# Another order of the pair chunks and of the gathers around them, and the tanh's bias added in ScalarE's activation

### What is the reference?

```
e  = eight embedding rows per sample, 1024 wide           # gathered by ids
xn = e[:, [2, 3]]                                         # the "not" fields
iv = e with fields 2, 3 replaced by tanh(relu(xn @ Wn1 + bn1) @ Wn2 + bn2)
and: pairs (0,1), (2,3):  relu([iv_a, iv_b] @ Wa1 + ba1) @ Wa2 + ba2
or:  pair  (4,5):         relu([iv_a, iv_b] @ Wo1 + bo1) @ Wo2 + bo2
z  = (sum of the three + iv of the fields in no pair) / count
h  = relu([z, dense] @ W_top1 + b_top1);  h = relu(h @ W_top2 + b_top2);  y = h @ W_top3
```

### What was edited?

The pair chunks get another order: eight and-chunks of the first output half, the first four of them gone through once for pair 0 and then again for pair 1; after them one and-chunk of the second output half and two or-chunks in turn. The pairs are listed pair by pair, so side i waits for slots 0 to i. The gathers, the turns of the slots, the side splits and the sums are placed anew, and the tanh's bias, before an addition by VectorE, is given to ScalarE's activation, which reads PSUM.

```diff
@@ -68,9 +68,13 @@
 
 
 
-PAIR_ORDER = [(0, kk, n) for kk, n in [(0, 0), (0, 1), (1, 0), (1, 1), (0, 2), (1, 2), (2, 0), (2, 1),
-                                       (2, 2), (3, 2), (3, 0), (0, 3), (3, 1), (1, 3), (2, 3), (3, 3)]]
-PAIR_ORDER += [(1, kk, n) for kk in range(KC) for n in range(4)]
+PAIR_ORDER = [(0, kks + kk, n) for kks in (0, KC // 2) for n in range(2) for kk in range(KC // 2)]
+AND_LAST = [(1, kk, n) for kk in range(KC) for n in range(2)]
+OR_BOTH = [(half, kk, n) for half in range(2) for n in (2, 3) for kk in range(KC)]
+for i, chunk_of_and in enumerate(AND_LAST):
+    PAIR_ORDER += [chunk_of_and] + OR_BOTH[2 * i:2 * i + 2]
+
+BY_PAIR = KC
 
 
 def pair_acc(half, n):
@@ -119,9 +123,9 @@
     6: [("hid", 0, 0), ("hid", 1, 0)],
     9: [("hid", 0, 1), ("hid", 1, 1)],
     13: [("tanh", 0, 0), ("tanh", 1, 0)],
-    19: [("tanh", 0, 1), ("tanh", 1, 1)],
-    36: [("and", 0, 0)],
-    37: [("or", 0, 0)],
+    C_PAIR + 2: [("tanh", 0, 1), ("tanh", 1, 1)],
+    33: [("and", 0, 0)],
+    39: [("or", 0, 0)],
     52: [("and", 0, 1)],
     53: [("or", 0, 1)],
     61: [("z", 0, 0)],
@@ -142,12 +146,8 @@
 WEIGHTS_FIRST = (61,)
 
 
-SIDES_AT = {15: [(0, 0), (2, 0), (1, 0), (3, 0)], 18: [(4, 0)],
-            19: [(0, 1), (2, 1)], 20: [(1, 1), (3, 1)], 21: [(4, 1)], 23: [(5, 0)], 28: [(5, 1)]}
-
-
-SIDE_LIST = (0, 2, 1, 3, 4, 5)
-SLOTS_BY_SIDE = {0: 2, 2: 2, 1: 4, 3: 4, 4: 5, 5: 6}
+SIDES_AT = {15: [(0, 0), (1, 0)], 16: [(2, 0)], 17: [(3, 0)], 18: [(0, 1), (2, 1)], 19: [(1, 1), (3, 1)],
+            23: [(4, 0)], 24: [(4, 1)], 27: [(5, 0)], 29: [(5, 1)]}
 
 
 
@@ -178,12 +178,12 @@
 
 EVAC = [("acc", A_PAIR), ("acc", A_PAIR + 1), ("sum", 0), ("acc", A_PAIR + 3), ("acc", A_PAIR + 4), ("sum", 1)]
 EVAC_NO = {step: n for n, step in enumerate(EVAC)}
-EVAC_AT = {32: (8, 9), 46: (11, 12)}
+EVAC_AT = {25: (8, 9), 46: (11, 12)}
 
 
 COPIES_AT = {4: [("hid", 0, 0), ("hid", 1, 0)], 8: [("hid", 0, 1), ("hid", 1, 1)],
              12: [("tanh", 0, 0), ("tanh", 1, 0)], 16: [("tanh", 0, 1), ("tanh", 1, 1)],
-             32: [("or", 0, 0)], 48: [("or", 0, 1)],
+             36: [("or", 0, 0)], 48: [("or", 0, 1)],
              60: [("z", 0, 0)], 64: [("z", 0, 1), ("z", 0, 2)], 68: [("top", 0, 0), ("top", 0, 1)]}
 COPIES = [t for at in sorted(COPIES_AT) for t in COPIES_AT[at]]
 COPY_NO = {t: n for n, t in enumerate(COPIES)}
@@ -192,8 +192,8 @@
             ("or", 0, 0): 10, ("or", 0, 1): 13,
             ("z", 0, 0): A_Z, ("z", 0, 1): A_Z + 1, ("z", 0, 2): A_Z + 1, ("top", 0, 0): A_T1, ("top", 0, 1): A_T1}
 
-RELU_AND_AT = {32: 0, 46: 1}
-SUM_AND_AT = {33: 0, 47: 1}
+RELU_AND_AT = {25: 0, 46: 1}
+SUM_AND_AT = {26: 0, 47: 1}
 
 ROW_TURNS = [t for t in TURNS if t[0] != "not"]
 ROW_NO = {t: n for n, t in enumerate(ROW_TURNS)}
@@ -201,15 +201,16 @@
 AND_ACC = {8: ("and", 0, 0), 11: ("and", 0, 1)}
 
 
-BIASED = [t for t in TURNS if t[0] in ("hid", "tanh", "or")]
+BIASED = [t for t in TURNS if t[0] in ("hid", "or")]
 BIASED_NO = {t: n for n, t in enumerate(BIASED)}
+TANH_NO = {t: n for n, t in enumerate(t for t in TURNS if t[0] == "tanh")}
 BIASES = {"hid": 0, "tanh": 1, "or": 2}
 
 
 
 SLOTS = F - 1
 ALL_SLOTS = SLOTS + NOTS
-REST_AT = {10: 0, 11: 1, 16: 2, 17: 3, 22: 4, 28: SLOTS, 40: SLOTS + 1, 41: 5, 44: 6}
+REST_AT = {10: 0, 11: 1, 20: 2, 21: 3, 22: SLOTS, 30: SLOTS + 1, 34: 4, 37: 5, 40: 6}
 REST_NO = {slot: n for n, slot in enumerate(REST_AT.values())}
 INDEX_SIDES_AT = 3
 LOAD_SIDE_AT = range(5, 5 + SIDES)
@@ -223,7 +224,7 @@
 Q = P // LANE
 QUARTER = H // Q
 GROUPS = ROWS // LANE
-SLOT_AT = {7: 0, 8: 1, 12: 2, 14: 3, 18: 4, 23: 5, 26: 6}
+SLOT_AT = {7: 0, 8: 1, 16: 2, 17: 3, 23: 4, 26: 5, 31: 6}
 
 
 I_IDS, I_FIELDS, I_BASE, I_IOTA, I_GROUP = (F * i for i in range(5))
@@ -359,6 +360,8 @@
             kind, i, half = turn
             if turn in BIASED_NO:
                 eng.wait_ge(biased, BIASED_NO[turn] + 1)
+            elif kind == "tanh":
+                eng.wait_ge(tanh_written, TANH_NO[turn] + 1)
             elif kind == "z":
                 eng.wait_ge(z_added, half + 1)
             else:
@@ -370,7 +373,7 @@
             kind, i, half = split
             if kind == "side":
 
-                eng.wait_ge(slot_turned, SLOTS_BY_SIDE[i])
+                eng.wait_ge(slot_turned, i + 1)
                 eng.wait_ge(tanh_written, NOTS * (half + 1))
             elif kind in ("hid", "or"):
                 eng.wait_ge(biased, BIASED_NO[split] + 1)
@@ -382,7 +385,7 @@
         def split_source(split, bases):
             kind, i, half = split
             if kind == "side":
-                return by_block(iv_flat[:, bass.ds(bases[SIDE_LIST.index(i)] * H, H)])[:, half * HT:(half + 1) * HT]
+                return by_block(iv_flat[:, bass.ds(bases[i] * H, H)])[:, half * HT:(half + 1) * HT]
             first, n = span(split)
             if kind == "z":
                 return z_sum[:, first:first + n]
@@ -443,12 +446,12 @@
                     pool.wait_ge(turned, TURN_NO["not", NOTS - 1, 1] + 1)
                 elif slot == 2:
                     pool.wait_ge(x_lo, SPLIT_NO["hid", NOTS - 1, 1] + 1)
+                elif slot == 3:
+                    pool.wait_ge(tanh_written, NOTS)
                 elif slot == 4:
-                    pool.wait_ge(tanh_written, NOTS)
-                elif slot == 5:
-                    pool.wait_ge(biased, BIASED_NO["tanh", NOTS - 1, 1] + 1)
+                    pool.wait_ge(tanh_written, 2 * NOTS)
                 elif slot == 6:
-                    pool.wait_ge(x_lo, SPLIT_NO["side", 5, 0] + 1)
+                    pool.wait_ge(x_lo, SPLIT_NO["side", 4, 0] + 1)
                 for g in range(GROUPS):
                     nc.gpsimd.indirect_dma_start(
                         iv[:, slot, g * QUARTER:(g + 1) * QUARTER], None, quarters,
@@ -536,8 +539,20 @@
                               [((("not", "hid")[layer], s), kk, a0 + 2 * half + s, kk == 0, kk == KC - 1)
                                for s in range(NOTS)])
 
-            opened = set()
+            for pair in range(2):
+                if pair == 1:
+                    for t in TURNS_AT[C_PAIR + 2]:
+                        turn(t)
+                for i, (half, kk, n) in enumerate(PAIR_ORDER[:BY_PAIR]):
+                    if pair == 0:
+                        pe.wait_ge(w_lo, C_PAIR + i + 1)
+                    mm = products(C_PAIR + i, ("side", 2 * pair + n), kk, A_PAIR + pair, i == 0, False)
+                    if pair == 1:
+                        mm.then_inc(chunk_done, 1)
+            opened = {A_PAIR}
             for i, (half, kk, n) in enumerate(PAIR_ORDER):
+                if i < BY_PAIR:
+                    continue
                 c, a, side = C_PAIR + i, A_PAIR + pair_acc(half, n), n % 2
                 first, last = a not in opened, c == acc_last_chunk(a)
                 opened.add(a)
@@ -629,9 +644,16 @@
             def turn_read(t):
                 kind, i, half = t
                 if kind == "tanh":
-                    act.wait_ge(biased, BIASED_NO[t] + 1)
-                    rows = by_block(iv[:, SLOTS + i, :])[:, half * HT:(half + 1) * HT]
-                    nc.scalar.activation(rows, rows, ACT.Tanh).then_inc(tanh_written, 1)
+                    n = TURN_NO[t]
+                    act.wait_ge(turned, n + 1)
+                    act.wait_ge(bias_in, 16)
+                    for j in range(HT):
+                        k = half * HT + j
+                        ins = nc.scalar.activation(
+                            by_block(iv[:, SLOTS + i, :])[:, k],
+                            psum[:, turn_bank(n), j * P:(j + 1) * P].rearrange("p (g l) -> p g l", l=LANE), ACT.Tanh,
+                            bias=bias_sb[:, BIASES["tanh"], k:k + 1])
+                    ins.then_inc(tanh_written, 1)
                 else:
                     split(t)
 
@@ -803,14 +825,11 @@
                 dve.wait_ge(turned, n + 1)
                 if BIASED_NO[t] == 0:
                     dve.wait_ge(bias_in, 16)
-                if kind == "tanh":
-                    rows = by_block(iv[:, SLOTS + i, :])[:, half * HT:(half + 1) * HT]
-                else:
-                    if t != ("hid", i, 0):
-
-                        dve.wait_ge(x_lo, SPLIT_NO[("hid", i, half - 1) if kind == "hid" else ("or", 0, 0) if half
-                                                   else ("hid", 0, 1)] + 1)
-                    rows = turned_sum[:, i, :].rearrange("p (k g l) -> p k g l", g=GROUPS, l=LANE)
+                if t != ("hid", i, 0):
+
+                    dve.wait_ge(x_lo, SPLIT_NO[("hid", i, half - 1) if kind == "hid" else ("or", 0, 0) if half
+                                               else ("hid", 0, 1)] + 1)
+                rows = turned_sum[:, i, :].rearrange("p (k g l) -> p k g l", g=GROUPS, l=LANE)
                 column = bias_sb[:, BIASES[kind], half * HT:(half + 1) * HT]
                 V.tensor_tensor(rows, psum[:, turn_bank(n), :].rearrange("p (k g l) -> p k g l", g=GROUPS, l=LANE),
```

(2 more changed lines are left out.)

### What did one profiled run look like?

How to read it: one execution, slowest core, us unless ns; L and a number is a source line. 1 busy time by engine, 2 the same in 40 slices (tenths; PEclk the granted TensorE clock), 3 DMA queues, 4 the chain that set the end, 5 groups by cost and what they waited for, 6 DMA issues and landing times.

```text
span 187.3 us, 2153 instructions; the slowest of 8 cores (181.1 to 187.3 us)
## 1 busy us (share of the span) xinstructions
PE 163.6 (87%) x702; PEld 127.5 (68%) x702; DVE 138.1 (74%) x183; ACT 97.4 (52%) x124; POOL 39.8 (21%) x36
## 2 busy tenths in 40 slices
PE   6759999999997589999995059999999999969894
PEld 3238788887885358888763047888888888847562
DVE  4954789968807899769780498787978797989803
ACT  3343773528403892388195123646553775687520
POOL 1810685004870830052074000000000000000000
PEclk9999999999999859999999756999999999999999
DMA  4999999985884589957768367988799779996000
GB/s 65 212 246 308 324 344 306 311 300 135 279 217 99 220 208 323 313 162 192 233 207 231 109 186 215 277 303 262 213 262 305 220 200 308 307 311 222 0 0 4
DMA packets 12515, 41.87 MB, mean 223 GB/s; under 512 B 2100, under 2 KB 2375, under 8 KB 12504
## 3 DMA queue, kind: packets, MB, share of 16 engines
q1 hardware_dynamic: 10840, 37.01, 64.5%
q0 software_dynamic: 1664, 4.72, 9.5%
HBM read 41.72 MB, written 0.00 MB: 223 GB/s over the span
## 4 chain that ended last, share of the span: by engine, by line
PE 27%; DMA 24%; DVE 17%; issue 13%; POOL 11%; ACT 5%; POOLq 1%; DVEq 0%; ACTq 0%
PE psum L503 24%; POOL iv L453 11%; DMA iv<-in_table,quarter_idx 10%; DVE w_hl L761 9%; DMA w_raw<-in_weights 8%; DMA not_rows<-in_table,idx 4%; ACT w_hl L599 3%; PE psum L479 2%; DVE iv L831 1%; DVE x_hl L778 1%; ACT x_hl L613 1%; DVE not_rows L852 1%; DMA small_i<-in_small 1%; POOLq L239 1%; DVE iv L815 1%
## 5 line engine op out<-in xcount | busy, mean ns | idle before, releaser
L503 PE MATMUL psum<-w_hl,x_hl 128*128 128x512 f32 x600 | 147.5, 404 | 14.4 <-DVE x_hl L778 9.6
L503 PEld LDWEIGHTS psum<-w_hl,x_hl 128*128 128x128 f32 x600 | 114.6, 194 | 42.1 <-DVE x_hl L778 10.7
L761 DVE TENSOR_TENSOR w_hl<-w_raw,w_hl 128x1024 fp32r<-128x1024 f32 x69 | 82.8, 1220 | 12.2 <-ACT w_hl L599 11.5
L599 ACT ACTIVATE w_hl<-w_raw 128x1024 fp32r<-128x1024 f32 x69 | 70.9, 1052 | 29.3 <-PE psum L503 16.6
L453 POOL DMA_INDIRECT iv<-in_table,quarter_idx x28 | 34.6, 1236 | 56.4 <-DVE iv L815 14.1
L831 DVE STREAM_TRANSPOSE iv<-iv 128x1024 f32<-128x1024 f32 x7 | 8.7, 1241 | 15.1 <-DMA iv<-in_table,quarter_idx 9.5
L625 ACT ACTIVATE row_buf<-psum 128x512 f32<-128x512 f32 (+1 forms) x15 | 7.4, 533 | 10.5 <-PE psum L503 10.5
L613 ACT ACTIVATE x_hl<-iv 128x512 fp32r x12 | 7.1, 620 | 10.5 <-DVE iv L831 10.3
L778 DVE TENSOR_TENSOR x_hl<-psum,x_hl 128x256 fp32r<-128x256 f32 (+1 forms) x10 | 5.0, 528 | 8.3 <-ACT x_hl L613 8.2
L778 DVE TENSOR_TENSOR x_hl<-iv,x_hl 128x512 fp32r<-128x512 f32 x12 | 7.9, 690 | 3.7 <-ACT x_hl L613 3.7
L479 PE MATMUL psum<-ident,row_buf 128*128 128x128 f32 x60 | 8.6, 276 | 2.2 <-ACT row_buf L625 2.2
(11 more groups left out here) (67 smaller groups left out, 35.9 us busy)
## 6 DMA issues: line engine op xcount, KB each, us to landing
w_raw<-in_weights SPq DMA_DIRECT2D x69, 512.0 KB
bias_row<-in_bias_a SPq DMA_DIRECT2D x1, 512.0 KB, 8.6
iv<-in_table,quarter_idx POOLq DMA_INDIRECT x28, 6.8
w_top_sb<-in_w_top SPq DMA_DIRECT2D x1, 128.0 KB
ident<-in_identity SPq DMA_DIRECT2D x1, 64.0 KB
not_rows<-in_table,idx POOLq DMA_INDIRECT x4, 7.5
small_i<-in_small SPq DMA_DIRECT2D x1, 43.5 KB, 2.3
w_dense_sb<-in_w_dense SPq DMA_DIRECT2D x1, 34.0 KB
```

The lines of the kernel that those rows point to most:

```text
L503: mm = nc.tensor.matmul(acc(a), x_hl[:, X_OF[key], x, k * P:(k + 1) * P], w_hl[:, c % HL_RING, w, cols], start=start and x == 0 and t == 0 ...
L599: nc.scalar.activation(w_hl[:, c % HL_RING, 0, :], w_raw[:, c % RAW_RING, :], ACT.Copy).then_inc(w_hi, 1)
L761: V.tensor_tensor(w_hl[:, c % HL_RING, 1, :], w_raw[:, c % RAW_RING, :], w_hl[:, c % HL_RING, 0, :], ALU.subtract).then_inc(w_lo, 1)
```

### What were the times without the change?

| | |
|---|---|
| time, median of 3 runs | 189.84 us (189.51 to 190.41) |
| the profiled execution: its own time / its span | 189.15 us / 187.3 us |
| TensorE busy (matmul) | 163.6 us, 87% |
| VectorE busy | 138.1 us, 74% |
| ScalarE busy | 97.4 us, 52% |
| weight splits: VectorE L761, ScalarE L599 | 69 x 1.22 us, 69 x 1.05 us |
| DMA | 41.87 MB, mean 223 GB/s |
| granted clock of the cores, as a share of full speed | 0.945 to 0.962 |

### What happened to the run time?

The kernel now needs 7.1% less time.

| | before | after |
|---|---|---|
| time, median | 190.12 us (4 runs, 189.51 to 190.42) | 177.07 us (4 runs, 175.78 to 179.68) |
| time, undisturbed executions | 190.12 us (4) | 176.32 us (3, 175.78 to 177.82) |
| ratio of the undisturbed | | 0.9295, 95% interval 0.9218 to 0.9371 |
| the profiled execution: its own time / its span | 189.15 / 187.3 us | 175.78 / 174.0 us |
| spans of the eight cores | 181.1 to 187.3 us | 170.0 to 174.0 us |

What follows compares the result with a forecast made beforehand. Gathers that VectorE awaits in its fixed order, not TensorE's work, were taken to bound the kernel around the change. Of 18.2 us gross, 4 to 5 were given back: 189.8 - 13.6 = 176.3 us, between 170.5 and 183.

Steps and rivals of the forecast that it cites:

- The second halt: At chunk 26 VectorE waits for the last slot's gather; TensorE idles 8.76 us, then loses 2.9 to slower matmuls; most goes.
- The first halt: VectorE waits for slot 2's gather before the tanh's bias; TensorE idles 4.4 us and loses 2.2 to lower clock; all goes.
- ScalarE's bias: ScalarE reads the turned tanh rows itself, helping remove the early idling; VectorE loses four bias additions of 0.68, 2.7 us.
- The sum of 18.2 us: Gross gain from both places where TensorE waits: 4.4 + 2.2 + 8.8 + 2.9 us, not all to be had.
- What is given back: 4 to 5 us off the gross gain: eight and-chunks hold about 28 us of VectorE work against 22 of TensorE's.
- The way to the other side: VectorE meets the turns of slots 3 to 5 some 6 us early, halting weight splits: about 192 us; slower given 0.07.

### Why was the prediction right?

The prediction was 176.3 us, with 170.5 to 183 as its range; 177.07 was measured, from 190.12. The undisturbed executions alone give 176.32; the times below are such as well.

The main cause is that VectorE no longer halts long at the turn (its transpose) of a slot of rows whose gather is still under way. VectorE runs through a fixed list; a turn that waits for a gather holds back the weight splits, the bias and the and-sum behind it, and TensorE has only a few us of split chunks in hand. Before, it stood still 5.6 us ahead of slot 2 and 7.7 us ahead of the last slot. With nothing but the last slot's turn moved from chunk 26 to 38, the old kernel took 181.18 us against 189.48 on the same chip; by the ratios of the executions that is 4.8% of the 7.0% that the whole change gave, two thirds. With the turns of slots 2 and 3 moved as well it took 179.27 us, 5.7%, or four fifths. With the last turn put back to chunk 26 the new kernel's time rose from 176.32 to 180.59 us.

The rest is not clear in the times, since the intervals of the old kernel with three turns moved and of the new one overlap. In the timelines the new kernel is 4.5 us ahead of it at chunk 52 (median 135.0 against 139.5 us), but only 0.5 us at the product with the dense features, where the z stage ends (157.6 against 158.1): nearly all that the new order of chunks and the rest of the change had added was handed back in that stage.

Point by point:

- **The second halt, 8.8 us and 2.9 of lower clock.** The prediction gave its end as 11.7 us. The last turn alone, at 38, shortened the stretch from TensorE's transposes of the tanh's second half to those of the first and-rows from 46.1 to 34.9 us (medians over the cores), 11.2. Right in mechanism and size. It moved the turn to chunk 31, but did not say why that is a good place: in the old order it is a bad one, because the sum of the two and-pairs stands at 32 and 33; with the turn moved there VectorE's halt of 3.8 us cost TensorE 4.5 (185.78 us). In the new order that sum is already done at 25 and 26.
- **The first halt, 4.4 us and 2.2 of lower clock.** It said that four and-chunks on pair 0, needing slots 0 and 1 only, ScalarE's own bias, and later turns would take all of it. After, TensorE idles nowhere before the pairs, and at most 1.6 us inside the second pass (core 7), where the fourth side comes in. Moving those two turns in the old order, beyond the last one, took 2.2 us off the stretch from the tanh to chunk 52; TensorE still idled 3.9 to 4.3 us before the pairs on four cores where slot 3's gather landed late, 1.3 to 2.3 on three, and not at all on one. From there to the new kernel it is another 4.4 us up to chunk 52. The order of the chunks and the pair-by-pair pass share that with the new start of the gathers and with ScalarE's bias, which is 1.1 of it. How the rest divides was not tried.
- **The sum of 18.2 us.** From the turn of the tanh's first half to chunk 52 the median core became 16.7 us quicker (100.8 to 84.1). The gross sum was 1.5 too large.
- **What is given back, 4 to 5 us.** The size came out, 1.5 us in the sum above and 3.2 in the z stage, but for another reason than the one given, so that the forecast's closeness owes something to luck. The prediction put it mainly on VectorE, with 28 us of its work against 22 of TensorE's in the row of eight and-chunks. VectorE was in fact nearly full there (an almost unbroken row from 76 to 96 us), but TensorE idled only 0.6 to 2.5 us for it. What came back was 3.2 us in the z stage, which the prediction had as waiting for weights "as before". It waits longer than before: TensorE reaches chunk 52 sooner, with about two chunks fewer loaded, and DMA brings them at the same 289 GB/s (5.7 MB in 19.6 us before, 6.7 MB in 23.1 us after). A part of the 3.2 us is a lower clock: behind a wait 18 matmuls took 5.3 to 6.0 us in place of 4.37 on five cores, and on two before. With the last turn back at 26, the stretch to chunk 52 was 5.3 us longer and the z stage 3.0 us shorter, which fits weights that set the pace there.
- **ScalarE's bias.** The prediction named it among what removes the first halt. Put back on VectorE in the new kernel, the time was 177.40 us, within the spread of the new kernel's (175.78 to 177.82). So its engine hardly matters once the turn stands elsewhere; that the bias cost time before because it stood behind the waiting turn is read from the timeline and was not tried alone. Eight small activations of 128x128 are no quicker than what they replace: 2.18 us for one half of both slots, against 1.94 from VectorE's first bias addition to the end of ScalarE's second tanh. The Trainium skill ("ScalarE: Activation LUTs", "Step-by-step: what each stage is for") says that an instruction's scale and bias are applied before the lookup as one fused step. By its section "What ACT_TABLE_LOAD costs", 280 ns + 0.833 ns for each of 128 columns with the bias as a pointer operand, less about 93 ns of overlap between neighbours, an estimate is 387 ns for one and 294 ns from one to the next; this trace agrees within a tenth, with a median of 380 ns and eight in 2.18 us, 272 ns each.
- **The way to the other side, 192 us.** It supposed that the later gathers of slots 3 to 5 would meet VectorE early. Only slot 3 did, 1.19 us on the slowest core and 0.4 to 2.9 on the others. The gathers of slots 4 and 5 were started by the second half of the tanh, from 75.6 us on, and the slots were turned at 88 and 98 us without a wait for them.

### What carries over to other kernels?

Where an engine works through a fixed list, look at each of its waits for a DMA and ask what stands behind it in the list: here moving one entry of one table, a wait for rows that no stage needed for another 30 us, gave two thirds of the gain. Put such a step behind the last thing that others wait for, not merely later: five chunks later it stood ahead of a sum that TensorE was waiting for, and that kernel took 185.78 us in place of 181.18. When halts go, look next at the stage that follows: the weights that had come in during the halt are then missing, and 3 of 17 us were handed back. And try the smallest part of a change first: three entries of one table brought the old kernel within 0.5 us of the new one at the dense product.

### What did the runs show of the hardware?

- TensorE's granted clock fell behind some of the waits, and the loss came on top of them: 12 matmuls behind 3.29 us of idle time took 4.60 us (383 ns each, granted clock 0.63), 32 behind 3.88 us took 9.14 (286 ns), while 60 behind 0.86 us took 13.87 (231 ns) and 60 behind 1.91 us took 13.88. The first two cost 1.8 us each beyond the wait, and the 8.76 us before the change cost 2.9. The clock has two levels, 1.2 and 2.4 GHz, and both stand in these rows: 458 ns for each of 12 matmuls at a granted clock of 0.50, twice the 229 ns of 120 at 1.00. A rate in between is that of a stretch that holds both. The length of the wait alone does not tell whether the clock falls: in the old kernel with three turns moved, last at 31, 32 matmuls behind 2.46 us of idle time on core 5 took 7.56 us (236 ns), while in the new kernel with the last turn back at 26, 12 behind 2.32 us on core 3 took 283 ns each.
- The first core to end and the last differ by 4 us in the same execution after the change (170.0 to 174.0 us), and the slowest had been late from the start: it turned its first hidden rows at 33.35 us, the median core at 29.7. In its timeline TensorE waits 3.14 us for the first gather, of the rows for "not", and starts on them at 11.23 us (7.97 to 9.76 us on the other seven cores). That this decides which core is last is suggested by this one execution and not shown.
